# Heads 1 to 5 of causal attention: the diagonal mask by eight more stack rows and GpSimd selects, on 8 cores

**Profile.** One profiled execution on the slowest core, in us unless ns is written; L12 is line 12 of the kernel. 1 busy time (PEld: TensorE's weight loads), 2 busy tenths in 40 slices (PEclk: granted clock), 3 DMA queues, 4 the chain that ended last, 5 costly groups with the idle time before them and its releaser, 6 DMA issues.

```text
span 173.5 us, 3939 instructions; the slowest of 8 cores (171.0 to 173.5 us)
## 1 busy us (share of the span) xinstructions
PE 161.3 (93%) x1451; PEld 118.4 (68%) x1451; DVE 114.7 (66%) x273; ACT 93.8 (54%) x203; POOL 61.4 (35%) x109
## 2 busy tenths in 40 slices
PE   6999999799769999999999999998999999999992
PEld 6988999478235554545454544455899999999991
DVE  4696698595793879997998479378355555565111
ACT  3287627242844859586787848763754444441111
POOL 8980040046640204230512155220006666665400
PEclk9999999999987999999999999999999999999999
DMA  5999202667828412374457307770013510000003
GB/s 152 218 330 332 91 32 77 171 155 159 177 84 185 145 54 57 74 292 122 189 163 276 116 7 222 195 249 3 0 17 108 152 44 0 4 0 0 0 0 121
DMA packets 11684, 20.69 MB, mean 119 GB/s; under 512 B 2530, under 2 KB 5090, under 8 KB 11538
## 3 DMA queue, kind: packets, MB, share of 16 engines
q1 hardware_dynamic: 11666, 20.46, 40.3%
HBM read 18.32 MB, written 2.10 MB: 118 GB/s over the span
## 4 chain that ended last, share of the span: by engine, by line
PE 75%; DMA 7%; issue 6%; DVE 5%; SPq 4%; ACT 2%; DVEq 0%; ACTq 0%
PE banks L1347 18%; PE banks L1238 10%; PE banks L1359 9%; PE banks L1215 8%; PE banks L1173 7%; PE banks L1255 4%; PE banks L1086 4%; DMA x_in<-in_x_keys 3%; DMA q_rows<-q_rows_dram 3%; PE banks L1098 3%; PE banks L1130 2%; PE banks L1218 2%; PE banks L1078 2%; DVE masked L908 2%; SPq L388 1%
## 5 line engine op out<-in xcount | busy, mean ns | idle before, releaser
L908 DVE CUSTOM_DVE_ANT_0 masked<-banks,mask 128x1024 bf16<-128x1024 f32 (+3 forms) x64 | 45.8, 752 | 14.0 <-PE banks L1173 13.6
L684 ACT ACTIVATE probs<-banks 128x512 f32<-128x512 f32 (+3 forms) x88 | 40.4, 527 | 17.7 <-PE banks L1218 15.1
L1173 PE MATMUL banks<-k_stack,q_stack 112*128 112x512 bf16 (+1 forms) x96 | 24.9, 328 | 5.0 <-DVE maxima L908 4.7
L1215 PE MATMUL banks<-q_stack,k_stack 115*128 115x512 bf16 (+1 forms) x96 | 28.6, 330 | 0.9 <-ACT probs L684 0.8
L1347 PE MATMUL banks<-xn_hi,up_hi 128*128 128x256 f32 (+1 forms) x88 | 24.9, 283 | 0.4 <-DVE xn_lo L1044 0.4
L1347 PE MATMUL banks<-xn_hi,up_lo 128*128 128x256 f32 (+1 forms) x88 | 24.9, 283 | 0.0
L1347 PE MATMUL banks<-xn_lo,up_hi 128*128 128x256 f32 (+1 forms) x88 | 24.9, 282 | 0.0
L562 POOL CAST wd_hi<-wd_raw 128x512 fp32r<-128x512 f32 (+1 forms) x8 | 9.7, 1208 | 27.5 <-PE banks L1359 27.5
L1238 PE MATMUL banks<-probs,v_all 128*32 128x256 f32 (+7 forms) x448 | 18.8, 298 | 0.0
L1173 PEld LDWEIGHTS banks<-k_stack,q_stack 112*128 112x128 bf16 x96 | 8.0, 98 | 14.7 <-DVE maxima L908 7.1
L1215 PEld LDWEIGHTS banks<-q_stack,k_stack 115*128 115x128 bf16 x96 | 9.2, 97 | 12.5 <-ACT probs L684 6.1
(11 more groups left out here) (134 smaller groups left out, 297.7 us busy)
## 6 DMA issues: line engine op xcount, KB each, us to landing
up_raw<-in_wgu_t SPq DMA_DIRECT2D x10, 512.0 KB, 5.1
wd_raw<-in_wd_t SPq DMA_DIRECT2D x10, 256.0 KB, 3.7
x_in<-in_x_keys SPq DMA_DIRECT2D x8, 256.0 KB, 6.5
q_rows<-q_rows_dram SPq DMA_DIRECT2D x8, 192.0 KB, 3.8
k_stack<-k_rows_dram SPq DMA_DIRECT2D x6, 192.0 KB, 4.3
w_in<-in_wqkv_t SPq DMA_DIRECT2D x1, 1024.0 KB, 11.6
wo_in<-in_wo_t SPq DMA_DIRECT2D x4, 256.0 KB, 2.9
k_rows_dram<-k_parts SPq DMA_DIRECT2D x2, 384.0 KB, 3.4
```

The lines of the kernel that those rows point to most:

```text
L684: act.activation(probs[:, (NS * n + j) % PRING, at:at + cols], ring_ps[i % ERING][:, 0:cols], ACT.Exp, scale=SCALE).then_inc(ring_read, 1)
L908: dve.tensor_tensor_reduce(masked[:, i % MRING, 0:w], max_ps[:, b0:b0 + w], mask[:, SEQ - w:], 1.0, NEG, ALU.add, ALU.max, maxima[:, n % 2 ...
L1173: mm = pe.matmul(max_ps[:, b0 + k0:b0 + k1], q_stack[s][0:STACK, g * GCOLS:(g + 1) * GCOLS], k_stack[0:STACK, n, k0:k1], start=True, stop= ...
L1215: mm = pe.matmul(ring_ps[i % ERING][:, at:at + cols], k_stack[0:STACKM, n, t * P:(t + 1) * P], q_stack[s][0:STACKM, q0:q0 + cols], start=T ...
```

**Timings so far.**

| | us |
|---|---|
| median of 3 executions (lowest to highest) | 176.02 (175.40 to 176.38) |
| the profiled execution, its own time | 175.26 |
| its span on the slowest core (all cores) | 173.5 (171.0 to 173.5) |
| busy in that span: TensorE matmul, weight load | 161.3, 118.4 |
| VectorE, ScalarE, GpSimd | 114.7, 93.8, 61.4 |
| chain of work that ended last: TensorE | 75% of the span |
| hidden products (line 1218), 64 of them | 13.3, at 220 ns each |

**Computes.**

```python
q = _apply_rope(q, cos, sin); k = _apply_rope(k, cos, sin)
k = jnp.repeat(k, GROUPS, axis=1); v = jnp.repeat(v, GROUPS, axis=1)
logits = jnp.einsum('bhqd,bhkd->bhqk', q, k) * scale
causal = jnp.tril(jnp.ones((q_len, q_len), dtype=bool))
logits = jnp.where(causal[None, None], logits, jnp.finfo(logits.dtype).min)
attn = jax.nn.softmax(logits, axis=-1)
out = jnp.einsum('bhqk,bhkd->bhqd', attn, v)
out = out.transpose(0, 2, 1, 3).reshape(bsz, q_len, NH * HD)
return out @ Wo.T
```

**Patch.** In heads 1 to 5, and for the first three key tiles of head 6, no hidden product is made. The stacked operands have eight more rows, one for each tile: in the keys, ones at the tokens of later cores' blocks of that tile; in the queries, the mask value at the columns of that tile's own queries. They are loaded once by five transfers. What is hidden inside a core's own 32 rows is set to zero by GpSimd's affine select on the probabilities, and the value products wait for it. The copied sums and values have a buffer for each parity of the pair. The two inversions of a pair are placed in two successive heads, and its normalisation into the odd head. The 1024-wide scores for the maxima of two heads ahead follow unit 2 and not unit 3; the copy of a head's output follows the exponential of unit 2 and not that of unit 1; the copy of queries into the stack moves for head 2. Head 0, the rest of head 6 and head 7 keep the hidden product.

```diff
 STACKM = STACK + PARTS
+STACKL = STACKM + SEQ // P
 SLOTS = 4
...
 PAIR_OF_ONES = float(np.array([0x3F803F80], np.uint32).view(np.float32)[0])
+PAIR_OF_NEGS = float(np.array([0xFF62FF62], np.uint32).view(np.float32)[0])
 DVE_TILES = (1, 3, 5, 7)
...
 RING_AT = {what: i for i, what in enumerate(RING)}
+FIRST_UNIT = {j: min(e for e in range(NU) if UNITS[e][0] == j) for j in range(NS)}
 LAST_UNIT = {j: max(e for e in range(NU) if UNITS[e][0] == j) for j in range(NS)}
...
 FIRST_MAX_AFTER = {0: [(1, 4)], 1: [(1, 3)], 2: [(1, 2), (1, 1)], 3: [(1, 0)], 4: [(2, 7)], 5: [(2, 6)], 7: [(2, 5)], 9: [(2, 4)]}
-MAX_AFTER = {0: [(1, 3)], 1: [(1, 2), (1, 1)], 2: [(1, 0)], 3: [(2, 7)], 4: [(2, 6)], 6: [(2, 5)], 8: [(2, 4)]}
+MAX_AFTER = {0: [(1, 3)], 1: [(1, 2), (1, 1)], 2: [(1, 0), (2, 7)], 4: [(2, 6)], 6: [(2, 5)], 8: [(2, 4)]}
+
+
+def hidden_by_pe(n, t):
+
+    return n in (0, NKV - 1) or n == NKV - 2 and t >= 3
+
+
+def step_of(t):
+    return min(t, NS - 1)
+
+
+def cleared_count(n, t):
+
+    return sum(not hidden_by_pe(m, u) for m in range(n + 1) for u in range(ST) if (m, u) <= (n, t))
...
         neg_max_t = sb("neg_max_t", [PARTS * ST, P], BF16)
-        o_vals = sb("o_vals", [P, 2, OWN])
-        o_sums = sb("o_sums", [P, 2, OWN])
+        o_vals = sb("o_vals", [P, 2, 2, OWN])
+        o_sums = sb("o_sums", [P, 2, 2, OWN])
         sums = sb("sums", [P, OWN])
...
             sp.dma_start(half_rows[:, :], v_rows).then_inc(masks_in, 16)
+            sp.wait_ge(const_set, 2)
+            sp.dma_start(k_stack[STACKM:STACKL, :, :].bitcast(F32), k_later.to_broadcast([ST, NKV, SEQ // 2])
+                         ).then_inc(later_in, 16)
+            for s in range(SLOTS):
+                sp.dma_start(q_stack[s][STACKM:STACKL, :].bitcast(F32), q_tiles).then_inc(later_in, 16)
             store_k(0)
...
+            def clear(n, t):
+
+                if hidden_by_pe(n, t):
+                    return
+                j = step_of(t)
+                own = probs_of(n, j, t)[0:GR, 0:GCOLS].rearrange("p (h r) -> p h r", r=GR)
+                pool.wait_ge(ring_read, RING_AT["exp", n, FIRST_UNIT[j]] + 1)
+                pool.affine_select(out=own, in_=own, compare_op=ALU.is_ge, fill=0.0, base=0, pattern=[[0, GH], [1, GR]],
+                                   channel_multiplier=-1).then_inc(cleared, 1)
+
             def join_sums(pair):
                 pool.wait_ge(o_copied, 4 * pair + 4)
-                pool.tensor_tensor(o_sums[:, 0, :], o_sums[:, 0, :], o_sums[:, 1, :], ALU.add).then_inc(sums_joined, 1)
-                pool.tensor_tensor(o_vals[:, 0, :], o_vals[:, 0, :], o_vals[:, 1, :], ALU.add).then_inc(vals_joined, 1)
+                sums_of, vals_of = o_sums[:, pair % 2, :, :], o_vals[:, pair % 2, :, :]
+                pool.tensor_tensor(sums_of[:, 0, :], sums_of[:, 0, :], sums_of[:, 1, :], ALU.add).then_inc(sums_joined, 1)
+                pool.tensor_tensor(vals_of[:, 0, :], vals_of[:, 0, :], vals_of[:, 1, :], ALU.add).then_inc(vals_joined, 1)
...
                 pool.wait_ge(vals_joined, pair + 1)
-                pool.tensor_tensor(attn[:, pair, :], o_vals[:, 0, :], sums[:, :], ALU.mult).then_inc(attn_done, 1)
+                pool.tensor_tensor(attn[:, pair, :], o_vals[:, pair % 2, 0, :], sums[:, :], ALU.mult).then_inc(attn_done, 1)
...
             for n in range(NKV):
+                clear(n, 0)
                 if n + 1 < NKV:
                     split_neg_max(n + 1)
+                clear(n, 1)
                 if n >= 2 and n % 2 == 0:
                     join_sums(n // 2 - 1)
-                if n >= 2 and n % 2 == 0:
-                    normalise_pair(n // 2 - 1)
+                for t in range(2, ST):
+                    clear(n, t)
+                    if t == 4 and 3 <= n < NKV - 1 and n % 2:
+                        normalise_pair(n // 2 - 1)
+                if n == NKV - 2:
+                    normalise_pair(LAST_PAIR - 1)
                 for i in DOWN_AT.get(n, ()):
...
                     act.wait_ge(masks_in, 32)
-                if pair:
-                    act.wait_ge(sums_moved, pair)
-                    act.wait_ge(attn_done, pair)
-                act.activation(o_sums[:, odd, :], o_ps, ACT.Copy, scale=half_rows[:, 1 - odd:2 - odd]).then_inc(o_copied, 1)
-                act.activation(o_vals[:, odd, :], o_ps, ACT.Copy, scale=half_rows[:, odd:odd + 1]).then_inc(o_copied, 1)
+                if pair >= 2:
+                    act.wait_ge(attn_done, pair - 1)
+                act.activation(o_sums[:, pair % 2, odd, :], o_ps, ACT.Copy, scale=half_rows[:, 1 - odd:2 - odd]).then_inc(o_copied, 1)
+                act.activation(o_vals[:, pair % 2, odd, :], o_ps, ACT.Copy, scale=half_rows[:, odd:odd + 1]).then_inc(o_copied, 1)
...
                 else:
+                    exp_unit(n, e)
                     if n >= 1 and e == LAST_UNIT[0] + 1:
                         copy_o(n - 1)
-                    exp_unit(n, e)
                     if n == 0 and e in LATE_PARTS:
...
                     dve.wait_ge(attn_done, pair)
-                dve.stream_shuffle(sums[:, :], o_sums[:, 0, :], swap).then_inc(sums_moved, 1)
+                dve.stream_shuffle(sums[:, :], o_sums[:, pair % 2, 0, :], swap).then_inc(sums_moved, 1)
...
                         rotate(LATE[(5 - g) // 2])
-                    if g == 3 and n + 1 < NKV and n >= 1:
+                    if g == (3 if n > 1 else 1) and 1 <= n < NKV - 1:
                         stack_queries(n + 1)
...
                             move_sums(n // 2 - 2)
-                        if g in (5, 4):
-                            invert_half(n // 2 - 2, 5 - g)
+                        if g == 4:
+                            invert_half(n // 2 - 2, 0)
+                    if n >= 5 and n % 2 and g == 5:
+                        invert_half(n // 2 - 2, 1)
             def split_up(i):
...
                     pe.wait_ge(neg_in[s], neg_count(n))
+                if n == 1 and e == 0:
+                    pe.wait_ge(later_in, 16 * (1 + SLOTS))
                 at = 0
...
                     diagonal = q0 == GCOLS * t
-                    mm = pe.matmul(ring_ps[i % ERING][:, at:at + cols], k_stack[0:STACKM, n, t * P:(t + 1) * P],
-                                   q_stack[s][0:STACKM, q0:q0 + cols], start=True, stop=not diagonal)
-                    if diagonal:
+                    by_product = diagonal and hidden_by_pe(n, t)
+                    rows = STACKL if diagonal and not by_product else STACKM
+                    mm = pe.matmul(ring_ps[i % ERING][:, at:at + cols], k_stack[0:rows, n, t * P:(t + 1) * P],
+                                   q_stack[s][0:rows, q0:q0 + cols], start=True, stop=not by_product)
+                    if by_product:
                         mm = pe.matmul(ring_ps[i % ERING][:, at:at + GCOLS], ident16[:, :], hidden[:, :], start=False, stop=True)
...
                 pe.wait_ge(ring_read, RING_AT["exp", n, LAST_UNIT[j]] + 1)
+                if not hidden_by_pe(n, tiles[-1]):
+                    pe.wait_ge(cleared, cleared_count(n, tiles[-1]))
                 if j == 0 and n == 0:
...
     masks = np.stack([later.T, later]).astype(np.float32)
+    tile_of = np.eye(ST, dtype=np.float32)[:, None, :, None]
+    after = (place >= GR * (c + 1)).astype(np.float32)[::2]
+    k_later = (tile_of * after).reshape(ST, 1, SEQ // 2) * np.float32(PAIR_OF_ONES)
+    q_tiles = (tile_of * np.ones(GCOLS // 2, np.float32)).reshape(ST, COLS // 2) * np.float32(PAIR_OF_NEGS)
     return (order, np.ascontiguousarray(np.tile(cos_t, (NKV, 1))), np.ascontiguousarray(np.tile(sin_t, (NKV, 1))),
-            np.ascontiguousarray(masks))
+            np.ascontiguousarray(masks), np.ascontiguousarray(k_later), np.ascontiguousarray(q_tiles))
```

More of the change, by code:

```diff
@@ L144, in max_room, with build @@
     return 0
-def build(nc, x_keys, x_own, wqkv_t, wo_t, wgu_t, wd_t, cos_t, sin_t, masks, v_rows, out):
+def build(nc, x_keys, x_own, wqkv_t, wo_t, wgu_t, wd_t, cos_t, sin_t, masks, v_rows, k_later, q_tiles, out):
     with ExitStack() as ctx:
@@ L246, in build @@
         masks_in = sem("masks_in")
+        later_in = sem("later_in")
+        cleared = sem("cleared")
         const_set = sem("const_set")
@@ L1004, in last_head @@
                     dve.wait_ge(attn_done, pair)
-                dve.scalar_tensor_tensor(o_sums[:, 0, to], o_last[a], half_rows[:, 0:1], o_sums[:, 0, to], ALU.mult, ALU.add
+                dve.scalar_tensor_tensor(o_sums[:, LAST_PAIR % 2, 0, to], o_last[a], half_rows[:, 0:1], o_sums[:, LAST_PAIR % 2, 0, to], ALU.mult, ALU.add
                                          ).then_inc(sums_joined, 1)
-                dve.scalar_tensor_tensor(o_vals[:, 0, to], o_last[a], half_rows[:, 1:2], o_vals[:, 0, to], ALU.mult, ALU.add
+                dve.scalar_tensor_tensor(o_vals[:, LAST_PAIR % 2, 0, to], o_last[a], half_rows[:, 1:2], o_vals[:, LAST_PAIR % 2, 0, to], ALU.mult, ALU.add
                                          ).then_inc(vals_joined, 1)
```

(9 more changed lines are left out.)

**After the run.** Change in run time: -1.3%.

The median is 172.94 us over five executions (172.84 to 174.00), against 176.02 us before. The ratio is 0.987, with a 95% interval of 0.9835 to 0.9909. Executions in a slower state (over 1.5% above the fastest of their kernel, or with one die well behind the other) are left out of all ratios, intervals, median spans and counts of cores here, while a median time includes them unless a run says otherwise. The time of 172.94 lies in the forecast range, 0.4 us under the forecast of 173.3. The sum behind it came about only in part.

The account below looks back on a forecast made before the run. TensorE's order was taken to set the end in the middle heads, with short stops for VectorE's maxima. Gains of 2.4 and 1.5 less 1.2 us of waiting took 2.7 us off 176.0: 173.3 us, range 171.6 to 175.3.

Parts of the forecast that it names:

- The mask: Heads 1 to 6: hidden products leave TensorE, 2.4 us gained, against 1.2 us of new waiting for GpSimd's clears.
- 43 removed products: TensorE, eight in each of heads 1 to 5, three in head 6: 0.056 us each, 2.4 us gained.
- new waits for GpSimd's selects: Value products reaching tile 6 wait for GpSimd's last clears: 0.2 us per head, 1.2 us lost over six heads.
- The eight more stack rows: Stacked operands of TensorE's products: the added rows were taken to lengthen no matmul.
- The earlier 1024-wide scores: Scores one unit earlier shorten TensorE's 0.42 us weight-load wait for VectorE: about 0.25 us in each of six heads, 1.5 us.
- The five added transfers: Loads of the added stack rows: issued while the queue has nothing else, with no cost in the sum.

**Why the forecast time came out, and which steps were wrong.**

The change is measured at 172.94 against 176.02 us (ratio 0.987). Two parts of it were shown to gain and one to lose; the main cause of the gain is the mask without products.

**The mask: right in the net.** The forecast took 2.4 us for the 43 removed products on TensorE, less 1.2 us of new waits for GpSimd's selects, 1.2 us net. With the products put back alone the kernel took 174.36 us, 1.4 us more (1.3 us by the ratios), and a head 7.96 us in place of 7.72. The waits are seen where they were expected: the products with a head's last values take 0.93 to 0.95 us in the middle heads, and 0.76 with the hidden products back. That is the forecast 0.2 us in heads 2 to 4; heads 1 and 5 have at most 0.13 us and head 6 none, so some 0.7 us in all and not 1.2. No run removed the products without these waits, so the gross 2.4 us is not shown by itself. The eight more stack rows lengthen no product: one of 512 columns takes at most 0.39 us with 115 rows and with 123.

**The earlier 1024-wide scores: wrong.** The forecast gave them 1.5 us, 0.25 in each of six heads, because a TensorE weight load waited 0.42 us for VectorE behind unit 6. With the scores put back to their old place alone the heads stayed some 7.72 us apart and the ratio to the kernel before was 0.987 as well, so in this kernel the term measured nothing. The wait changed its owner: TensorE now stops 0.43 to 0.50 us ahead of the same unit 6 for ScalarE, in both places of the scores.

**ScalarE's copies: not seen.** The forecast gave their move no term. They were moved from before to behind the exponential of unit 2. In their old place they ran while ScalarE had nothing to exponentiate; behind it they hold up the exponentials that follow by 0.71 us (73.65 to 74.36 in one head), and the 0.64 us that ScalarE waits ahead of unit 2 stay empty. The ring has three banks, so TensorE's unit 6 waits for the bank of unit 3. With the copies put back alone the kernel took 171.94 us, 1.0 us less than the change, heads 7.50 us apart, and the stops of TensorE's matmuls for ScalarE between 60 and 99 us went from 2.5 us to none. So this part of the change costs 1.0 to 1.3 us, about what the earlier scores were meant to bring, and it may hide what they are worth.

**The copy of head 2's queries: not seen, and the second cause.** The forecast read the middle heads of one core and did not compare the cores. In about half of the executions of the kernel before (16 of 31 beside the experiments) some core has a mean clock of 0.991 or less; such cores have a median span of 173.8 us where the others have 171.7. In the profiled execution it is core 3, after a stop of TensorE near 48 us, in the timeline and by windows of a microsecond (length, TensorE busy and its instructions, granted clock, DMA share, GB/s):

```profile
47.09 0.55 DVE L917 COPY q_stack<-q_rows 112x1024 bf16<-112x1024 bf16 x1 [0.52 <-DMA q_rows<-q_rows_dram]
...
48.87 0.59 PE L1173 MATMUL banks<-k_stack,q_stack 112*128 112x512 bf16 x2 [1.46 <-DVE maxima L908]
```

```profile
48.00:49.00 1.00, 0.13 (x1) 1.00 0.30 89
49.00:50.00 1.00, 1.00 (x6) 1.00 0.01 2
50.00:51.00 1.00, 0.50 (x4) 1.00 0.14 45
51.00:52.00 1.00, 1.00 (x7) 0.52 0.50 176
52.00:53.00 1.00, 1.00 (x8) 0.50 1.03 154
53.00:54.00 1.00, 1.00 (x14) 0.50 0.90 244
54.00:55.00 1.00, 1.00 (x15) 0.78 1.10 215
```

VectorE waits for a transfer of queries, in order, with the maxima of head 1 behind the copy; TensorE stops 1.46 us for these maxima; and the granted clock then stands at 0.50, 1.2 in place of 2.4 GHz, until past 54 us. The Trainium skill, page "TensorE: Matmul & The Clock Gate", section "Part 1: The HAM clock gate", says that the array's clock has these two levels and that how busy the array has lately been sets them; the rows agree that far: 0.50 behind a microsecond with 0.13 us of work and another with 0.50, and 1.00 again behind a stretch of full work. They do not show when it falls, as core 4 of the same profile, with 0.12 and 0.50 us of work in the same two microseconds, stayed at 1.00. In the changed kernel the copy stands behind the 512- and 384-wide maxima, and core 3 stops 0.69 us:

```profile
48.04 0.42 DVE L957 COPY q_stack<-q_rows 112x1024 bf16<-112x1024 bf16 x1
...
48.56 0.59 PE L1215 MATMUL banks<-k_stack,q_stack 112*128 112x512 bf16 x2 [0.69 <-DVE q_stack L957]
```

With only this move undone the kernel took 173.92 us, and 7 of 80 cores had a mean clock of 0.991 or less; the changed kernel had none of 40. With only this move made on the kernel before, no core of 80 had, where 12 of 136 had beside it, and the median fell by 0.7 us (174.98 to 174.23; ratio 0.9965, interval 0.992 to 1.0006). On cores with a mean clock above 0.991 the move does nothing: their median span is 171.7 us with it alone made, as before, and 170.7 us with it alone undone, as after.

**What makes the measured outcome.** The main cause is the mask without products: undone alone, it gives back 0.7% of the 1.3% (ratio 0.994 against 0.987). The stack copy of head 2 gives 0.6% when undone alone (0.993) and 0.35% when made alone (0.9965). The moved copies of the output lose 0.7% (0.980), and the earlier scores give nothing (0.987). Each ratio is known to 0.4 to 0.7% either way, so these shares are rough. The median spans of cores with a mean clock above 0.991 bear them out: 171.7 us before, 170.8 after, 171.9 with the products back, 169.6 with the copies back, 170.7 with the scores or the stack copy back. The mask is thus worth about 1.1 us on such a core and the copies cost about 1.2; as the whole change brings 0.9 us there, about 1 us more belongs to what was not undone by itself, the inversions in two heads and the buffers by pair, or to parts that act only together, such as the earlier scores with the copies in their old place. It fits that heads of 8.0 us, which had both inversions, are 7.7 us now, but this share is not shown. The stack copy comes on top, through the clock of the slowest core.

**The sum.** That the time came out 0.4 us from the forecast is partly luck. The forecast's 2.7 us stands beside 3.1 us between the medians, or 2.3 us by the ratio. The mask's net of 1.2 us was right; 1.5 us from the scores did not appear, and a loss of 1.0 us or more from the copies was not seen; against them stand a gain from the stack copy and one that is most likely the inversions', neither of which had a term. The five added transfers were given no cost, and none is shown: the scores of head 0 start at 44.6 us on the mean of the cores where they started at 44.0, but with the same transfers in the same place they start at 44.0 to 44.8 in the other runs, and at 44.4 with the stack copy alone, without these transfers.

**What to carry to other kernels.**

Compare the cores first: where the metric is the slowest core's time and one core stands out by 2 us at a mean clock of 0.990, find the stop ahead of its clock's fall before pricing the steady state. VectorE takes its instructions in order, so a copy that waits for a transfer passes the wait to everything behind it; here it belonged behind the maxima that TensorE was waiting for. When a transfer came later still, the same place was no longer late enough. Work that fills an engine's own wait should not be moved out of it without need: price the move of a small copy by what the engine did at that moment, not by the copy's length.

**What the runs showed of the hardware that was not expected.**

A stop of 1.46 us on TensorE amid thin work came ahead of the half clock on one core of the kernel before, and not on two others with the same stop (cores 1 and 4). In the profile with only the stack copy's move undone, two of four cores with a stop of 1.46 to 1.51 us fell to it. So one trace alone does not show what such a stop costs. In the profile of the kernel with the five transfers later, the five cores that stopped for 1.75 to 2.84 us all fell to it, and the three that stopped for 0.69 to 1.04 us did not.

VectorE's copy of queries took 0.36 us in one head and 0.98 us in another. In the second GpSimd had begun its multiplication just ahead; core 2 of the changed kernel, timeline:

```profile
78.26 0.72 POOL L589 TENSOR_TENSOR attn<-o_vals,sums 128x256 f32<-128x256 f32 x1
...
78.28 0.98 DVE L957 COPY q_stack<-q_rows 112x1024 bf16<-112x1024 bf16 x1
...
86.88 0.36 DVE L957 COPY q_stack<-q_rows 112x1024 bf16<-112x1024 bf16 x1
```

The Trainium skill, page "SBUF — State Buffer", section "Who interferes with whom", says that such copies of VectorE can need a port pair which GpSimd shares, and that the later of the two waits for the whole of the other's instruction. The rows agree: from 78.28 to the multiplication's end at 78.98 are 0.70 us, and 0.28 us are left for the copy. No run here varied this alone.
